# Two graph layers: one sequence of dense units in place of two loops

### What does this kernel compute?

```python
h = x @ W_enc.T + b_enc
for l in range(2):
    m = concat([h[row], h[col]], axis=-1)
    m = relu(m @ Wm1[l].T + bm1[l])
    m = m @ Wm2[l].T + bm2[l]
    agg = segment_sum(m, col, num_segments=6250)
    upd = concat([h, agg], axis=-1) @ Wu[l].T + bu[l]
    h = layer_norm(h + upd, gamma[l], beta[l])
y = h @ W_out.T + b_out
return layernorm(x + y)
```

### What does the change do?

The two loops over ticks become one over 650 units, with ticks numbered through both layers. The second layer's first chunk follows the first layer's last at once. Its A is loaded in seven pieces (of 8 windows, 7 before), each when the first layer's last chunk has used the same windows and the table piece is stored. The second layer's rows begin 22 ticks after its units and come at least 1.5 ticks apart, until they have caught up with their old places; its posts wait for their rows. The last chunk's post of a layer starts 2 ticks after its units, 4 before.

```diff
+ROWS_AFTER = 22
+ROW_TICKS = 1.5
+SLACK = 96
+LAST_POST_AT = 2
...
-        self.tau = []
-        for r in range(self.rows):
-            due = int(self.tick_of(r * ROW * nodes / edges)) - AHEAD
-            self.tau.append(max(0, due, self.tau[-1] + 1 if self.tau else 0))
...
+        self.last = LAYERS * self.ticks
+        self.tau, self.post_at = [], []
+        for layer in range(LAYERS):
+            for r in range(self.rows):
+                due = layer * self.ticks + int(self.tick_of(r * ROW * nodes / edges)) - AHEAD
+                held = layer * self.ticks + int(ROWS_AFTER + r * ROW_TICKS) if layer else 0
+                self.tau.append(max(held, due, self.tau[-1] + 1 if self.tau else 0))
+            for c in range(self.chunks):
+                at = layer * self.ticks + (c + 1) * self.units + (POST_AT if c + 1 < self.chunks else LAST_POST_AT)
+                into = [r for r in range(self.rows) if r * ROW * nodes / edges < (c + 1) * CHUNK + SLACK]
+                if layer:
+                    at = max(at, self.tau[self.rows + into[-1]] + ADD_LAG + 1)
+                self.post_at.append(max(at, self.post_at[-1] + POST_STEPS if self.post_at else 0))
...
-        A_PIECE = 7
+        A_PIECE = 8
...
+                def load_a(layer, k):
+
+                    to = slice(k * A_PIECE, min((k + 1) * A_PIECE, S))
                     if layer:
-                        sp.wait_ge(dense_ready, U)
...
+                        sp.wait_ge(dense_ready, U - P.units + (to.stop - 1) // 2 + 1)
+                        for q in range(2):
+                            sp.wait_ge(parts_stored[q], TABLE_STORES * stored_by(NS + (to.stop - 1) // 2 + 1, q))
+                    sp.dma_start(a_win[:, to, :, :].bitcast(fp32).rearrange("p s t f -> p s (t f)"), ap_dram[layer][:, to, :]
+                                 ).then_inc(a_in[k], 16)
...
+                for u in range(P.end):
+                    g = group_at(u)
+                    if g is not None and g + TB_SLOTS < LAYERS * NG:
+                        load_tb(g + TB_SLOTS)
...
+                        if u == U + max(k * A_PIECE // 2 - 16, ROWS_AFTER - 5 if k == len(a_in) - 1 else -P.units):
+                            load_a(1, k)
+                    if u == U + ROWS_AFTER - 4:
+                        tables_kept(1)
+                        h_kept(1)
+                        for n in range(R, R + min(lead, R)):
+                            load_b(n)
...
+                for u in range(P.end):
+                    if u < P.last:
+                        dense(u)
+                    if u in P.row_at:
+                        pick(P.row_at[u])
+                    if u - SUM_LAG in P.row_at:
+                        sum_up(P.row_at[u - SUM_LAG])
+                    beside = P.post_of(u)
+                    if beside:
+                        post(*beside)
```

More of the change, by code:

```diff
@@ L69, in __init__ @@
         self.ticks = self.chunks * self.units
-        self.tau = []
-        for r in range(self.rows):
-            due = int(self.tick_of(r * ROW * nodes / edges)) - AHEAD
-            self.tau.append(max(0, due, self.tau[-1] + 1 if self.tau else 0))
-        self.row_at = {t: r for r, t in enumerate(self.tau)}
-        self.end = max(self.ticks + POST_AT + POST_STEPS, self.tau[-1] + ADD_LAG + 1)
-        self.floor = [CHUNK * sum(self.post_tick(c) < t + ADD_LAG for c in range(self.chunks)) for t in self.tau]
+        self.last = LAYERS * self.ticks
[11 more added lines that the diff above has]
+                self.post_at.append(max(at, self.post_at[-1] + POST_STEPS if self.post_at else 0))
+        self.row_at = {t: n for n, t in enumerate(self.tau)}
+        self.end = max(self.post_at[-1] + POST_STEPS, self.tau[-1] + ADD_LAG + 1)
+        done = [sum(self.post_at[n // self.rows * self.chunks + c] < t + ADD_LAG for c in range(self.chunks))
+                for n, t in enumerate(self.tau)]
+        self.floor = [CHUNK * max(done[r::self.rows]) for r in range(self.rows)]
         self.fb_groups = -(-edges // FB_GROUP)
@@ L86, in tick_of, with batch_of @@
         return c * self.units + (pos - c * CHUNK) * self.units / self.width(c)
-    def post_tick(self, c):
-        return (c + 1) * self.units + POST_AT
     def post_of(self, tick):
[L93 to L96, removed]
+        for n, at in enumerate(self.post_at):
+            if at <= tick < at + POST_STEPS:
+                return (*divmod(n, self.chunks), tick - at)
+        return None
+    def batch_of(self, k):
+        layer, q = divmod(k, self.batches)
+        return layer, q, layer * self.rows + q * BATCH, min(BATCH, self.rows - q * BATCH)
     def by_pe(self, u):
@@ L114, in order_of, with batch_tick, chunk_at @@
         return before, change
-    def batch_tick(self, q, lead):
-        return max(-1, self.tau[q * BATCH] - lead)
+    def batch_tick(self, k, lead):
+        return max(-1, self.tau[self.batch_of(k)[2]] - lead)
+    def chunk_at(self, u, j):
+        n = u // self.units + 1
+        return n if u % self.units == min(j, self.units - 1) and n < LAYERS * self.chunks else None
 def build(nc, d, nodes, edges):
@@ L371, in stored_by, with group_of, unit_of, last_unit @@
             return (n - q + 1) // 2
-        def group_of(gg):
-            c, k = divmod(gg, P.groups)
+        def group_of(g):
+            c, k = divmod(g % NG, P.groups)
             return c, k * GROUP_S, min(GROUP_S, S - k * GROUP_S)
[L378 to L389, removed]
+        def unit_of(uu):
+            n, j = divmod(uu, P.units)
+            return n, j, min(2, S - 2 * j), P.width(n % NC)
+        def last_unit(g):
+            n, k = divmod(g, P.groups)
+            return n * P.units + min(2 * k + 1, P.units - 1)
+        def group_at(uu):
+            n, j = divmod(uu, P.units)
+            return n * P.groups + j // 2 if uu < P.last and j % 2 == 0 else None
         def unit_cols(buf, n, w):
             return buf[:, 0:n * w].rearrange("p (n w) -> p n w", w=w)
-        def units_before(n):
-            return n // NC * U + n % NC * P.units
+        def slot_free(k):
+            _, _, first, n = P.batch_of(k - 2)
+            return first + n
         block = ctx.enter_context(nc.Block())
@@ L462, in dense_layers @@
             def dense_layers():
[L463 to L499, removed]
-                    if layer:
-                        sp.wait_ge(dense_ready, U)
[L503 to L509, removed]
-                    for k in range(len(a_in)):
[L511 to L535, removed]
@@ new lines, in load_tb, with load_lrel @@
+                def load_tb(g):
+                    c, s, n = group_of(g)
+                    w = P.width(c)
+                    if g >= TB_SLOTS:
+                        sp.wait_ge(apart_ready, g - TB_SLOTS + 1)
+                    at = S * c * CHUNK + s * w
+                    sp.dma_start(tb[:, g % TB_SLOTS, 0:n * w], t_dram[:, at:at + n * w].broadcast_to([128, n * w])
+                                 ).then_inc(tb_in[g % TB_SLOTS], 16)
+                def load_lrel(k):
+                    _, q, _, n = P.batch_of(k)
+                    n *= CAP
+                    if k >= 2:
+                        sp.wait_ge(oht_ready, k - 1)
+                    flat = lrel_dram[q * BATCH * CAP_TILES:q * BATCH * CAP_TILES + n // TILE, :].rearrange(
+                        "(o r) e -> o (r e)", o=1)
+                    sp.dma_start(lrel_w[:, k % 2, 0:n], flat.broadcast_to([128, n])).then_inc(lrel_in[k % 2], 16)
@@ new lines, in dense_layers, with load_b @@
+                starts = []
+                def load_b(n):
+                    layer, r = divmod(n, R)
+                    if r % BATCH == 0:
+                        starts[:] = load_starts(r)
+                    if n >= ROW_SLOTS:
+                        sp.wait_ge(picked_ready, n - ROW_SLOTS + 1)
+                    sp.dma_start(b_win[0:PARTS * SPAN, n % ROW_SLOTS, :],
+                                 b_table[layer][bass.ds(starts[r % BATCH], SPAN), :].rearrange("n (t f) -> (n t) f", f=FEAT)
+                                 ).then_inc(b_in[n % ROW_SLOTS], 16)
@@ new lines, in load_bt @@
+                def load_bt(n):
+                    layer, c = divmod(n, NC)
+                    if n >= 2:
+                        sp.wait_ge(t_ready, plain_before[(n - 1) * P.units - 1] + 1)
+                        sp.wait_ge(bt_high, n - 1)
+                    sp.wait_ge(bt_stored, 16 * (n + 1))
+                    sp.dma_start(bt_c[:, n % 2, 0:P.width(c)], at_chunk(bt_dram[layer], c)).then_inc(bt_in[n % 2], 16)
+                def load_a(layer, k):
+                    to = slice(k * A_PIECE, min((k + 1) * A_PIECE, S))
+                    if layer:
+                        sp.wait_ge(dense_ready, U - P.units + (to.stop - 1) // 2 + 1)
[3 more added lines that the diff above has]
+                                 ).then_inc(a_in[k], 16)
@@ new lines, in dense_layers @@
+                lead = ROW_SLOTS - 2
```

(219 more changed lines are left out.)

199 lines of the change are left out of this document (removed).

### What does the profiler show before the change?

One profiled execution on the slowest core, in us unless ns is written; L12 is line 12 of the kernel. 1 busy time (PEld: TensorE's weight loads), 2 busy tenths in 40 slices (PEclk: granted clock), 3 DMA queues, 4 the chain that ended last, 5 costly groups with the idle time before them and its releaser, 6 DMA issues. The chain is left out here.

```text
span 2584.8 us, 34827 instructions
## 1 busy us (share of the span) xinstructions
PE 2029.8 (79%) x11206; PEld 1511.7 (58%) x11206; DVE 2117.4 (82%) x2983; ACT 1559.6 (60%) x1538; POOL 1236.3 (48%) x1094
## 2 busy tenths in 40 slices
PE   6839887738788878888888784787887888888887
PEld 3428777726566665655666563565655656565565
DVE  9998899948878878786887762699898989888884
ACT  2400000047777778776777763587787877777773
POOL 2000000057656657465665612676676766666640
PEclk7555555567978879797887786689899999889886
DMA  4411000075555555465555535565555556555541
GB/s 167 136 49 37 28 25 12 3 247 158 169 152 173 176 162 170 149 177 161 173 155 161 166 83 185 163 179 168 161 169 154 164 164 179 163 169 162 157 116 36
DMA packets 209244, 360.53 MB, mean 139 GB/s; under 512 B 83101, under 2 KB 134561, under 8 KB 209057
## 3 DMA queue, kind: packets, MB, share of 16 engines
q1 hardware_dynamic: 128538, 241.89, 30.4%
q0 software_dynamic: 34560, 70.85, 10.9%
q10 hardware_dynamic: 45960, 45.49, 5.2%
HBM read 311.84 MB, written 46.25 MB: 139 GB/s over the span
## 5 line engine op out<-in xcount | busy, mean ns | idle before, releaser
L597 POOL DMA_INDIRECT rows<-a_table,src_ix x1080 | 1223.3, 1133 | 1261.9 <-issue 877.4
L853 PE MATMUL ps<-oh,a_win 128*128 128x508 f32 (+1 forms) x2548 | 903.8, 469 | 201.8 <-ACT oh L1097 93.6
L853 PEld LDWEIGHTS ps<-oh,a_win 128*128 128x128 f32 x2548 | 502.9, 219 | 379.3 <-issue 128.1
L1097 ACT ACTIVATE oh<-oh,part 128x2032 fp32r<-128x2032 f32 (+3 forms) x338 | 612.9, 1813 | 11.0
L1095 ACT ACTIVATE oh<-tb,part 128x2032 fp32r<-128x2032 bf16 (+3 forms) x338 | 608.5, 1800 | 10.9 <-issue 7.2
L1423 DVE TENSOR_TENSOR t_sum<-ps,bt_c 128x1016 f32<-128x1016 f32 (+3 forms) x442 | 495.5, 1125 | 48.7 <-PE ps L853 48.2
L1447 DVE SCALAR_TENSOR_TENSOR d_acc<-t_sum,d_acc 128x1016 f32<-128x1016 f32 (+2 forms) x416 | 469.0, 1127 | 10.1
L1113 ACT ACTIVATE pre<-pre 128x384 f32<-128x384 f32 x360 | 186.8, 520 | 393.5 <-DVE pre L1463 363.2
L879 PEld LDWEIGHTS ps<-oh_e,pre 128*128 128x128 f32 x2160 | 328.6, 217 | 34.0 <-issue 7.0
L879 PE MATMUL ps<-oh_e,pre 128*128 128x42 f32 x2160 | 322.3, 297 | 10.2 <-ACT pre L1113 5.2
L1475 DVE TENSOR_TENSOR acc<-acc,ps 128x42 f32 x360 | 70.1, 195 | 240.0 <-PE ps L879 236.3
(11 more groups left out here) (169 smaller groups left out, 1923.2 us busy)
## 6 DMA issues: line engine op xcount, KB each, us to landing
tb<-t_dram SPq DMA_DIRECT2D x288, 508.0 KB
lrel_w<-lrel_dram SPq DMA_DIRECT2D x90, 384.0 KB
rows<-a_table,src_ix POOLq DMA_INDIRECT x1080
ap_dram<-a_parts ACTq DMA_DIRECT2D x50, 256.0 KB
a_win<-ap_dram SPq DMA_DIRECT2D x14, 896.0 KB, 17.2
b_win<-b_table SPq DMA_DIRECT2D x360, 31.5 KB
b_table<-b_parts ACTq DMA_DIRECT2D x100, 84.0 KB
a_table<-a_full ACTq DMA_DIRECT2D x50, 128.0 KB, 2.3
```

What stands on the lines that cost most here:

```text
L597: pool.indirect_dma_start(out=rows[:, n % ROW_SLOTS, t * FEAT:(t + 1) * FEAT], out_offset=None, in_=a_table[layer][:, :], in_offset=bass.I ...
L853: last = mm(out, a_win[:, s, t, :], oh[:, gg % OH_SLOTS, at:at + w], start=(t == 0), stop=(t == A_PARTS - 1 and not mixed))
L1097: go(made, made, ACT.Relu, bias=part[:, 5:6], scale=-1.0).then_inc(oh_ready, 1)
```

### What were the times without the change?

| | |
|---|---|
| median of 3 runs | 2601.74 us (2600.61 to 2602.14) |
| the profiled execution's own time | 2586.67 us |
| its span | 2584.8 us |
| VectorE (DVE) busy | 2117.4 us, 82% |
| TensorE (PE) busy | 2029.8 us, 79% |
| ScalarE (ACT) busy | 1559.6 us, 60% |
| GpSimd (POOL) busy | 1236.3 us, 48% |

### What happened to the run time?

New time over old: 1.0117, so slower.

The kernel became slower: 2627.36 us in the median of four runs (2620.16 to 2635.33), against 2601.18 us, a ratio of 1.0117 with a 95% interval of 1.0066 to 1.0167. The profiled execution has a span of 2618.4 us, 33.6 us above the 2584.8 us of before; the medians lie 26.2 us apart. What follows on single stretches is read from the two profiled executions.

What follows compares the result with a forecast made beforehand. At the border only the order of work was taken to bound the kernel, elsewhere VectorE. Gains of 45 and up to 10 us, against two losses of 5 us, were summed to about 44 us less: 2558 us, range 2545 to 2576.

Steps and rivals of the forecast that it cites:

- The hole at the border: Between first layer's last fold and second layer's early dense units: about 50 us with one dense unit done, 45 us gain.
- The wait for the last tables: At the border, the transfer queue waits for the last table pieces: an estimated loss of 5 us.
- The two losses of 5 us: At the border: the last step's chain in order with dense units, and the transfer queue's table wait, 5 us each.
- the terms of the sum: 45 us of filled idle time, up to 10 us from a start without the row burst, two losses of 5 us.
- only moves later: Second layer's 180 rows: their VectorE work, 0.54 us each for the add alone, is moved later without growing.
- its 10%: Away from the border, VectorE is busy 540.9 of 600 us, 90%, and idles the remaining 10% anyway.
- The warning: Second layer's rows: gathers, some 4 us a row against about 3, could hold engines back 63 us, giving about 2620 us.

### Why was the prediction wrong?

**The main cause.** The change was forecast to bring the kernel to 2558 us and brought it to 2627.36. The change's rows (the gathered edges) come 1.5 ticks apart in the second layer, 1.72 before, and so every second row has its neighbour in the next tick. TensorE picks a row only when VectorE has taken the row before out of the one PSUM bank for picked rows, and the sum of an earlier row, for which VectorE waits, stands behind that pick in TensorE's order. With the spacing of 1.5 the rows keep to the same two of every three ticks through a chunk, and where these are not the ticks with TensorE's long unit (in which it adds B itself), a chunk takes 91 us in the mean instead of 73. With the sum put before the pick, and the rows where the change has them, the kernel took 2544.45 us. The 250 units behind the second layer's first 25 then took 778.0 us, against 841.8 with the change and 741.0 before it. (About 19 us more were gained in the first layer, whose rows the change leaves alone.) With the rows 1.718 ticks apart the same units took 778.1 us. So some 64 of the 101 us that they had become longer are shown to come from this; without them the changed kernel would have taken about 2564 us, an estimate from these two numbers, inside the forecast range.

**The hole at the border: right.** The prediction took 50 us of idle time at the border for the gain, about 44 us after its losses. From unit 300 of the first layer to unit 25 of the second VectorE is idle 39.6 instead of 83.1 us: 43.5 us less. Unit 25 came 68.0 us earlier (1639.3 instead of 1707.3 us), because 16.4 us of rows' work was also moved behind it and the first layer had ended its first 300 units 8.1 us earlier, within the 12 us that this stretch differs from profile to profile. The wait for the last tables, put at 5 us, is there too, as 8.9 us in which TensorE stood for a one-hot matrix. The two losses of 5 us were read from no row, and the terms of the sum make 35 to 45 us, so that the 44 stands at their upper end; that it agrees so closely with 43.5 is in part luck.

**The step that failed: "only moves later".** The prediction held VectorE's work fixed and let it idle its 10%, wherever the rows went. The work was as forecast, 2119.9 us in the whole span against 2117.4; the idle time was not. In the 250 units after the first 25, VectorE was busy 685.5 instead of 666.7 us and idle 156.3 instead of 74.3 us. These 82.0 us outweigh the 43.5 of the border and the 9.0 by which the first layer's 300 units were shorter; with some 4 us of small differences that makes the loss of 33.6 us between the spans. Most of the 82.0 us, 76.6 of them, is VectorE's longer wait for TensorE's sums of rows (121.9 instead of 45.3 us). The share of busy time measured at one spacing did not hold at the other, because the two engines wait for each other in their lists.

**Place, not number.** With the rows, as close together, kept off the long unit, the kernel took 2707.93 us; with all of them on the long unit and the one before it, 2583.33 us. VectorE's wait for the sum was 185.4 us in the 250 units of the first and 72.8 us in those of the second. The spacing of 1.5 put into the kernel before, alone and in both layers, gave 2706.96 us and the same threefold pattern of chunks (88.6 to 93.2 us in the second layer with rows off the long unit, 77.2 to 77.8 with rows on it and the one before). That the long unit hides the wait, because it stands between the two picks of a pair, fits the durations (1.16 us for a short unit at the faster clock, against 1.21 us of VectorE for the unit and 0.55 us for the row before the bank is free), but the runs show the effect of the place and not this reason by itself. Why rows on the first and third tick of each three cost less than rows on the first and second (86 against 91 us a chunk) stays open.

**The warning that was put on the wrong engine.** The way to a slower time was seen in the rows, but in their gathers: three of 1.13 us a row against 1.5 ticks. The gathers took 1120 ns and waited themselves for VectorE to free their slots, 165.7 us in the 250 units. The rows did hold the engines back, through the bank and the order of TensorE's list. The warning's 0.35 us a row was worked out from no row, and that its 2620 us lie close to the measured 2627.36 is luck.

**What is left.** With the rows only on the long unit and the one before it, or with the sum in front, or with the old spacing of 1.718 ticks in the new loops, the 250 units took 782.9, 778.0 and 778.1 us, not the 741.0 of before. In the first two 11 and 15 us are rows' work that was moved there. The rest, 31 us and 22 us of idle time, and 40 us with the old spacing, was not traced to one thing, and that the joined loops cost some of it is not excluded. With the old spacing 27.6 of the 40 us are again VectorE's wait for the sums (72.9 instead of 45.3 us). The first layer's ticks 0 to 299, whose list of units and rows is the same in five of the profiles, took 976 to 988 us, so that some 12 us lie within what one profile can tell. The old spacing did not save the kernel, 2634.59 us, because its rows then end in the last narrow chunk and push the last posts back: the end behind the 250 units took 65.6 us longer than before.

**The clock follows.** TensorE was busy 692.4 instead of 611.8 us in the 250 units, although only 18 rows were added, at 0.34 us for a pick and 0.8 us for a sum. The granted clock was 0.78 in a chunk of 95.3 us and 0.93 in one of 76.0, means between the two levels of 1.2 and 2.4 GHz. Ahead of two waits of 1.33 and 1.80 us in the slow chunk the granted clock was 1.00, and a matmul of 508 columns took 0.39 us; behind them it fell to 0.50 (from 1915.5 us on), and a matmul of the same size took 0.63 us. With the same rows in the same ticks and the sum in front the mean was 0.90 instead of 0.84. So the waits came first in this place, and the lower clock made what followed longer; what it adds to the whole loss was not measured by itself. The Trainium skill, "TensorE: Matmul & The Clock Gate", section "What's actually happening", has it that the clock is set by how busy TensorE has been recently; the trace agrees, in that the clock fell behind those two waits.

### What carries over to other kernels?

When work is moved within the lists of engines that run in order, its busy time moves with it, but its waits are made anew, as here the 76.6 us: look for buffers of which there is only one and for pairs of waits between two engines, and ask what stands behind them in each list. A spacing that shares a period with another pattern in the loop locks the two together, well or badly (2583.33 and 2707.93 us here); time each phase by itself before a mean is believed. Where two steps of one tick do not depend on each other, try first the one that another engine waits for: here that exchange took the changed kernel from 2627.36 to 2544.45 us, and the first layer, whose rows had not been moved, gained from it too.

### What had not been expected

One wait of 1 to 2 us on each side, repeated with every pair of rows, made chunks of nearly the same work take 76 or 95 us. VectorE's instructions kept their lengths (the row's add took 543 ns before and after), and all of VectorE's loss was idle time. Taking away the largest wait in the list, VectorE's for the sum, by letting it ask a tick later changed nothing, 2630.51 us: TensorE then waited 70.2 us for VectorE's add and VectorE 60.1 us for TensorE's units. Asking later was not the way to cut that wait; an exchange of two neighbouring steps in TensorE's list was.
